# TensorE issues matmuls of ones ahead of its waits for operand stacks and for the first maximum rows

## The chip, the cores and the metric

One Trainium2 chip (trn2), one core. The metric is device time in microseconds (us) of the core, the median of several runs; lower is better.

## The reference

Four layers over x, float32 of shape (2, 512, 128) (2 batches b, 512 tokens, 128 features, 16 heads of 8), with a context of 154 rows per batch. Cut to what is computed:

```python
x = x + L0_xattn(layernorm(x), ctx, pad_mask, sub_mask)  # "cross 0": 16 heads, keys and values from ctx, both masks
x = x + L0_ffn(layernorm(x))   # causal self-attention with normed q and k, then 4 experts, top 2, GELU / SiLU
x = x + L1_xattn(layernorm(x), ctx)                      # "cross 1": 16 query heads, 4 key heads, no mask
x = x + L1_ffn(layernorm(x))   # 8 experts, top 2, and a shared expert, GELU
# each attention:
scores = q @ k.T * scale + mask;  p = softmax(scores);  out = p @ v
```

## The kernel before

**Tiles.** Tokens lie in 8 tiles of 128 (4 per batch). An attention layer is cut into 8 items N of four heads (4 items per batch): items 0 to 7 are cross 0, 8 to 15 the self-attention, 16 to 23 cross 1. So that bf16 matmuls give scores of float32 accuracy, VectorE and ScalarE split each query and key matrix into three bf16 parts (`split`, L1261 to L1263, and `hi_part`, L660), and SyncE copies the parts by DMA into stacks of 96 rows: `QA` for queries, `KS` and `K1` for keys (`stack_dmas`, L401). A stack takes nine DMAs: three for part 0, three for part 1, three for part 2. Ten stacks are made: `SP_K0`, `SP_Q0` (two, one per batch), `SP_K1`, `SP_SELF` (queries and keys of each batch), `SP_Q1` (two).

**An item.** (1) S: `s_job` (L922, with a mask matmul L924 or a causal one L926) computes scores with queries on the partitions; VectorE takes each row's maximum (`reduce`, L1270), splits it and TensorE transposes it (`maxima`, L932); ScalarE copies it (L692), and SyncE writes these "maximum rows" by DMA into three further rows of `QA` (`nrows`, L548). (2) T: `t_job` (L953, masks L955 and L957) computes the scores again with keys on the partitions and the maximum subtracted by those three rows; ScalarE exponentiates (L684). (3) `pass_v` (L976) multiplies by the values, ScalarE copies out (L674), `heads_to_rows` (L986) transposes back, VectorE divides by the denominator.

**Order.** Each engine's order is written out by hand as slots of one head. S of an item runs 6 or 7 slots ahead of its T (`LEAD`). Beside the slots, generators hand in the other layers' work in steps: normalisation and projections of the next layer (`prep_self`, `prep_cross1`), the feed-forward work. TensorE takes its instructions strictly in that order; so a matmul that waits holds all behind it.

**Banks.** S writes PSUM banks 3, 4 and 7 in turn and waits for the maximum of the job three before (`s_max`); T writes banks 0 and 1 in turn and waits for the exponential of the job two before (`probs`).

**The waits that the change touches.** The first S of a batch in a layer (N = 0, 4, 8, 12, 16, 20) waits in `wait_stacked` for the stack of its queries, at N = 8 and 12 for that of its keys too. Two semaphores count a stack's DMAs: `stacked` (parts 0 and 1, six DMAs) and `stacked3` (part 2, three DMAs). The first T of each item waits for its maximum rows (`max_rows`). `ones_b` is a bf16 tile of 128 x 512 ones that VectorE sets at the start (L1501); before, only DMAs read it.

Of the kernel before, what the change touches and what calls it, by code (L numbers as in the profile page):

```python
# [43 lines left out]
P = 128  # L44
B, S, D = 2, 512, 128
# [9 lines left out]
ITEMS = B * QUADS  # L55
# [12 lines left out]
CROSS0, SELF, CROSS1 = range(3)  # L68
# [7 lines left out]
SP_K0, SP_Q0, SP_K1, SP_SELF, SP_Q1 = 0, (1, 2), 3, 4, 8  # L76
N_SPLITS = 10
LATE_PIECES = 4


def columns(names):
# [109 lines left out]
def build(nc, early, late, consts, vecs, bs1, ws2, b2, bs2, bv, rscale, pad_mask, sub_mask, x, out):  # L191
    with ExitStack() as ctx:
# [6 lines left out]
        def sems(name, n):  # L199
            return [sem(f"{name}_{i}") for i in range(n)]  # L200
# [18 lines left out]
        ones_b = sb("ones_b", [P, 512], BF16)  # L219
# [47 lines left out]
        def bank(b, rows=P, n=512, at=0):  # L267
            return PS[0:rows, b, at:at + n]
# [35 lines left out]
        eps_set, consts_cast, pv_cleared = sem("eps_set"), sem("consts_cast"), sem("pv_cleared")  # L304
        vec_scaled = sem("vec_scaled")
        pool_fills = sem("pool_fills")
        ones_ready = sem("ones_ready")
        stack_fill = sem("stack_fill")
        ctx_mm, ctx_v = sem("ctx_mm"), sem("ctx_v")
        mask_ready, maskt_mm, maskt_ready = sem("mask_ready"), sem("maskt_mm"), sem("maskt_ready")  # L310
        stacked = sems("stacked", N_SPLITS)
        stacked3 = sems("stacked3", N_SPLITS)
        var_ready = sems("var_ready", 6)
        rstd_ready = sems("rstd_ready", 6)
        y_normed = sem("y_normed")
# [30 lines left out]
        def s_jobs(layer):  # L346

            if layer == SELF:
                return [((t,), P * (t + 1)) for t in S_ORDER]
            return [((0, 1), SC), ((2, 3), SC)]  # L350

        def t_jobs(layer):

            if layer == SELF:
                return [(j, P, P * j, sum(S - P * i for i in range(j))) for j in range(TB)]
            return [(j, KT, 0, S * j) for j in range(2)]
# [19 lines left out]
        def q_split(layer, b):  # L376

            return (SP_Q0[b], SP_SELF + 2 * b, SP_Q1 + b)[layer]

        def wait_stacked(e, k):  # L380

            e.wait_ge(stacked[k], 16 * 6)
            e.wait_ge(stacked3[k], 16 * 3)

        def stack_dmas(e, k, which):

            if k == SP_K0:
                dst, src, q_side = lambda at: K0[at:STACK:PITCH, :, :], lambda i: parts[:, k % 4, i, 0:B * SC], False
            elif k == SP_K1:
                dst, src, q_side = lambda at: K1[at:STACK:PITCH, :, :], lambda i: parts[0:KV * HD, k % 4, i, 0:B * SC], False  # L390
            else:
                q_side = k < SP_SELF or k >= SP_Q1 or k % 2 == 0
                b = SP_Q0.index(k) if k < SP_SELF else k - SP_Q1 if k >= SP_Q1 else (k - SP_SELF) // 2
                stack = QAv if q_side else KSv
                dst, src = lambda at: stack[at:STACK:PITCH, b, :, :], lambda i: parts[:, k % 4, i, :]
            for part in which:

                e.wait_ge(hi_ready if part == 0 else split_ready, k + 1)
                for other in range(3):
                    at = part * 3 + other if q_side else other * 3 + part  # L400
                    e.dma_start(dst(at), src(part)).then_inc((stacked if part < 2 else stacked3)[k], 16)  # L401

        def run_ffn0(hidden, outputs, attention_slot, gate_work, query_work, ahead=0):

# [465 lines left out]
        def _(pe):  # L870
# [19 lines left out]
            def by_tile(bk, b, w, n):  # L890
# [2 lines left out]
                    last = mm(bank(bk, P, n, n * t), yT[:, S * b + P * t:S * b + P * t + P], w, start=True, stop=True)  # L893
                return last

            def s_job(N, hh, k):
                layer, b, g = place(N)
                h = 4 * g + hh
                if g == hh == k == 0:
                    wait_stacked(pe, q_split(layer, b))  # L900
                    if layer == SELF:
                        wait_stacked(pe, SP_SELF + 2 * b + 1)
                        pe.wait_ge(pool_fills, FILL_ALL)
                        pe.wait_ge(consts_cast, 2)
                    if layer == CROSS1:
                        wait_stacked(pe, SP_K1)
                ts, w = s_jobs(layer)[k]
                sj = s_index(N, hh, k)
                bk = S_BANKS[sj % 3]
                if S_BANKS[sj % 3] == CTX_BANK and sj < 3:  # L910
                    pe.wait_ge(f32_ready, SP_K1 + 1)
                if sj >= 3:
                    pe.wait_ge(s_max, sj - 2)
                for i, t in enumerate(ts):
                    q = QAv[0:STACK, b, h, P * t:P * t + P]
                    if layer == SELF:
                        keys = KSv[0:STACK, b, h, 0:w]
                    elif layer == CROSS0:
                        keys = K0[0:STACK, h, SC * b:SC * b + SC]
                    else:  # L920
                        keys = K1[0:STACK, g, SC * b:SC * b + SC]
                    last = mm(bank(bk, P, w, w * i), q, keys, start=True, stop=layer == CROSS1)  # L922
                    if layer == CROSS0:
                        last = mm(bank(bk, P, w, w * i), ident_b[:, :], msk[:, b, t, :], start=False, stop=True)  # L924
                    if layer == SELF:
                        last = mm(bank(bk, P, P, P * t), ident_b[:, :], causal_b[:, :], start=False, stop=True)  # L926
                last.then_inc(s_mm, 1)
# [6 lines left out]
            def t_job(N, hh, k):  # L934
                layer, b, g = place(N)
                h = 4 * g + hh
                if hh == k == 0:
                    pe.wait_ge(max_rows[N % 2], 16 * (N // 2 + 1))
                    if N == 0:
                        pe.wait_ge(stack_fill, 16 * 4)  # L940
                        pe.wait_ge(maskt_ready, B)
                j, rows, q0, _ = t_jobs(layer)[k]
                tj = t_index(N, hh, k)
                bk = T_BANKS[tj % 2]
                if tj >= 2:
                    pe.wait_ge(probs, tj - 1)
                if layer == SELF:
                    keys = KSv[0:TOP, b, h, P * j:P * j + P]
                elif layer == CROSS0:
                    keys = K0[0:TOP, h, SC * b + CT[j]:SC * b + CT[j] + KT]  # L950
                else:
                    keys = K1[0:TOP, g, SC * b + CT[j]:SC * b + CT[j] + KT]
                last = mm(bank(bk, rows, S - q0, q0), keys, QAv[0:TOP, b, h, q0:S], start=True, stop=layer == CROSS1)  # L953
                if layer == CROSS0:
                    last = mm(bank(bk, rows), ident_b[0:KT, 0:KT], msk_t[:, b, S * j:S * j + S], start=False, stop=True)  # L955
                if layer == SELF:
                    last = mm(bank(bk, rows, P, q0), ident_b[:, :], causal_tb[:, :], start=False, stop=True)  # L957
                last.then_inc(t_mm, 1)
# [220 lines left out]
                    last.then_inc(y1_mm, 1)  # L1179


            pe.wait_ge(in_early, 16)
            mm(bank(0, P, B * SC), W("x0_k"), ctxT, start=True, stop=True).then_inc(ctx_mm, 1)
            mm(bank(CTX_BANK, KV * HD, B * SC), W("x1_k"), ctxT, start=True, stop=True).then_inc(ctx_mm, 1)
# [458 lines left out]
```

## Time and profile before

| | us |
|---|---|
| median of 3 runs | 418.03 (415.35 to 418.58) |
| profiled execution, its own time | 417.97 |
| its span (first to last instruction) | 416.2 |
| TensorE matmuls busy | 341.9 (82%) |
| VectorE busy | 231.5 (56%) |
| ScalarE busy | 216.4 (52%) |
| mean granted TensorE clock | 0.90 of full speed |

The span is cut from one execution; about 1.8 us of the time lie around it. Times below count from the span's start. PE is TensorE (matmuls), PEld its weight loads, DVE VectorE, ACT ScalarE, SPq SyncE's DMA queue. A matmul row's own time holds its pipeline's depth too; what a matmul costs beside its neighbours is the distance of their starts. "Granted clock" 1.00 is 2.4 GHz, 0.50 is 1.2 GHz.

### The profile page before, as it was taken

Reading aid. Unit: us, or ns where it says so; the run is one execution under the profiler, and the core shown is the slowest. Engines: PE = TensorE matmul, PEld = TensorE weight load, DVE = VectorE, ACT = ScalarE, POOL = GpSimd, SP = SyncE. Lnnn points to the kernel's source line nnn. Section 1 sums busy time; section 2 is a strip of 40 time slices with the busy share of each in tenths; the row PEclk is TensorE's granted clock in tenths of the full one; section 3 lists DMA queues with packets and bytes.
Section 4 is the critical chain, followed back from the end, with each engine's and each line's share of the span. In section 5 each row is a group of like instructions: output and inputs, shape, how many; then the busy total and the mean of one; then the engine's idle time right before and its main releaser. Section 6 shows DMA issues by size and latency. Waiting matters only on the chain.

```text
span 416.2 us, 6144 instructions
## 1 busy us (share of the span) xinstructions
PE 341.9 (82%) x2244; PEld 179.5 (43%) x2244; DVE 231.5 (56%) x708; ACT 216.4 (52%) x447; POOL 19.7 (5%) x18
## 2 busy tenths in 40 slices
PE   2576999978717979599988885998877999899796
PEld 0344555543203444244454323473463343433464
DVE  6967556661407679277776303055286666861651
ACT  2241666678601586266656728418504677676531
POOL 9700000000000000000010001000000000000000
PEclk9975999999955699699999999999995589999789
DMA  6333233000430004200000000000300300000000
GB/s 209 94 101 110 74 103 100 5 4 1 128 101 0 1 19 141 74 4 1 3 2 4 2 2 0 0 2 0 113 2 3 115 4 2 3 4 0 0 27 25
DMA packets 17031, 16.42 MB, mean 39 GB/s; under 512 B 2557, under 2 KB 16234, under 8 KB 17002
## 3 DMA queue, kind: packets, MB, share of 16 engines
q1 hardware_dynamic: 17002, 16.04, 12.7%
q8 instruction: 18, 0.29, 0.3%
q14 instruction: 11, 0.09, 0.1%
HBM read 4.78 MB, written 0.52 MB: 13 GB/s over the span
## 4 chain that ended last, share of the span: by engine, by line
PE 57%; DVE 16%; ACT 10%; DMA 7%; SPq 5%; issue 4%; ACTq 0%; DVEq 0%
PE PS L976 11%; PE PS L953 10%; PE PS L922 6%; SPq L401 5%; DVE nmax L1270 4%; PE PS L1102 4%; DMA QA<-nrows 4%; PE PS L1120 3%; PE PS L955 3%; PE PS L986 3%; PE PS L1098 2%; ACT PR L684 2%; PE PS L1174 2%; DVE Y L1251 2%; PE PS L883 2%
## 5 line engine op out<-in xcount | busy, mean ns | idle before, releaser
L1270 DVE TENSOR_REDUCE nmax<-PS 128x2 f32<-128x308 f32 (+4 forms) x256 | 113.3, 479 | 78.2 <-PE PS L926 39.4
L684 ACT ACTIVATE PR<-PS 96x512 f32<-96x512 f32 (+4 forms) x256 | 122.2, 513 | 57.7 <-PE PS L957 32.2
L922 PE MATMUL PS<-KS,QA 96*128 96x154 bf16 (+4 forms) x256 | 66.8, 291 | 16.9 <-issue 10.3
L953 PE MATMUL PS<-QA,KS 99*128 99x512 bf16 (+1 forms) x192 | 64.0, 337 | 14.5 <-DMA QA<-nrows 9.0
L922 PEld LDWEIGHTS PS<-KS,QA 96*128 96x128 bf16 x256 | 26.5, 105 | 53.2 <-DVE nmax L1270 23.8
L976 PE MATMUL PS<-PR,V 96*9 96x512 f32 x256 | 36.0, 637 | 0.6 <-ACT PR L684 0.6
L953 PEld LDWEIGHTS PS<-QA,KS 99*128 99x128 bf16 (+1 forms) x192 | 20.8, 108 | 32.7 <-ACT PR L684 14.4
L926 PE MATMUL PS<-causal_b,ident_b 128*128 128x128 bf16 x128 | 30.5, 239 | 0.0
L674 ACT ACTIVATE O<-PS 128x512 f32<-128x512 f32 x24 | 14.2, 594 | 28.7 <-PE PS L976 28.4
L953 PE MATMUL PS<-QA,K 99*96 99x512 bf16 x64 | 28.1, 457 | 1.2 <-ACT PR L684 1.2
L957 PE MATMUL PS<-causal_tb,ident_b 128*128 128x128 bf16 x128 | 28.2, 222 | 0.0
L1292 DVE RECIPROCAL rden<-PS 128x16 f32<-128x16 f32 x24 | 6.2, 257 | 34.3 <-PE PS L986 34.0
L976 PE MATMUL PS<-PR,VS 128*9 128x512 f32 (+3 forms) x256 | 24.1, 449 | 1.4 <-ACT O L674 1.4
L955 PE MATMUL PS<-msk_t,ident_b 96*96 96x512 bf16 x64 | 25.1, 392 | 0.0
L816 ACT ACTIVATE PR<-PS 128x512 f32<-128x512 f32 x26 | 15.0, 598 | 19.3 <-PE PS L1098 9.7
L924 PE MATMUL PS<-msk,ident_b 128*128 128x154 bf16 x128 | 24.9, 244 | 0.0
L922 PE MATMUL PS<-K,QA 96*128 96x154 bf16 x128 | 21.6, 263 | 4.0 <-issue 1.4
L1472 DVE SCALAR_TENSOR_TENSOR X<-PS,G,X 128x96 f32<-128x96 f32 x32 | 10.2, 318 | 19.9 <-PE PS L1120 19.0
L922 PEld LDWEIGHTS PS<-K,QA 96*128 96x128 bf16 x128 | 12.5, 112 | 18.2 <-issue 7.3
L692 ACT ACTIVATE nrows<-PS 48x128 bf16<-48x128 bf16 x24 | 6.4, 266 | 24.7 <-PE PS L932 24.7
L1098 PE MATMUL PS<-yT,wl 128*128 128x512 f32 x36 | 17.6, 608 | 1.9 <-ACT PR L816 1.9
L1102 PE MATMUL PS<-PR,wl 128*128 128x512 f32 x40 | 18.5, 597 | 0.5 <-ACT PR L816 0.5
(162 smaller groups left out, 462.3 us busy)
## 6 DMA issues: line engine op xcount, KB each, us to landing
QA<-parts SPq DMA_DIRECT2D x54, 128.0 KB
wl<-in_late SPq DMA_DIRECT2D x4, 665.5 KB, 4.1
KS<-parts SPq DMA_DIRECT2D x18, 128.0 KB
KS<-parts SPq DMA_DIRECT2D x9, 77.0 KB
cst<-in_consts SPq DMA_DIRECT2D x1, 552.0 KB, 6.3
X<-in_x SPq DMA_DIRECT2D x2, 256.0 KB, 5.0
out_x<-X SPq DMA_DIRECT2D x2, 256.0 KB, 2.3
QA<-nrows SPq DMA_DIRECT2D x24, 12.0 KB
```

The source lines that it names most:

```text
L401: e.dma_start(dst(at), src(part)).then_inc((stacked if part < 2 else stacked3)[k], 16)
L684: nc.scalar.activation(PRv[0:rows, N % 2, hh, at:at + S - q0], bank(T_BANKS[tj % 2], rows, S - q0, q0), ACT.Exp).then_inc(probs, 1)
L922: last = mm(bank(bk, P, w, w * i), q, keys, start=True, stop=layer == CROSS1)
L924: last = mm(bank(bk, P, w, w * i), ident_b[:, :], msk[:, b, t, :], start=False, stop=True)
L926: last = mm(bank(bk, P, P, P * t), ident_b[:, :], causal_b[:, :], start=False, stop=True)
L953: last = mm(bank(bk, rows, S - q0, q0), keys, QAv[0:TOP, b, h, q0:S], start=True, stop=layer == CROSS1)
L955: last = mm(bank(bk, rows), ident_b[0:KT, 0:KT], msk_t[:, b, S * j:S * j + S], start=False, stop=True)
L957: last = mm(bank(bk, rows, P, q0), ident_b[:, :], causal_tb[:, :], start=False, stop=True)
L976: last = mm(PS[32 * head:32 * head + HD + 1, PV_BANK, q0:S], v, PRv[0:rows, N % 2, head, at:at + S - q0], start=j == 0, stop=j == len(jobs ...
L1098: last = mm(bank(bk), W(w, chunks[0]), yT[:, tokens(b)], start=True, stop=True)
L1102: last = mm(bank(bk), W(w, chunks[i]), HB[:, s, :], start=i == 0, stop=i == len(srcs) - 1)
L1270: nc.vector.tensor_reduce(nmax[:, N % 2, at:at + len(ts)], PS[:, S_BANKS[sj % 3], 0:w * len(ts)].rearrange("p (t k) -> p t k", k=w), AX.X, ...
```

## The change

A helper `keep_busy(bk, n)` issues n bf16 matmuls of 128 x 128 ones by 128 x 512 ones into bank `bk`; nobody reads them, and the next real matmul of the same bank starts afresh (`start=True`). It is called in two places:

- In `s_job`, at the first S of a batch (N = 0, 4, 8, 12, 16, 20): the stack's DMAs are now counted by part on three semaphores, and `wait_stacked_busy` puts 5 such matmuls ahead of the wait for each part: 15 for a stack, 30 at N = 8 and N = 12, where two stacks are waited for. The wait for the bank (`s_max`) now stands ahead of them.
- In `t_job`, at the first T of a layer (N = 0, 8, 16): 6 such matmuls ahead of the wait for the maximum rows, and behind the wait for the bank.

In all 4 x 15 + 2 x 30 + 3 x 6 = 138 matmuls. TensorE also waits once at its start for `ones_b`. The other users of a stack (ScalarE, and TensorE for `SP_K0` and `SP_K1`) wait for three semaphores where they waited for two.

```diff
+FIRST_T_BUSY, STACK_BUSY = 6, 5
-        stacked = sems("stacked", N_SPLITS)
-        stacked3 = sems("stacked3", N_SPLITS)
+        stacked = [sems(f"stacked_{part}", N_SPLITS) for part in range(3)]
         def wait_stacked(e, k):
-            e.wait_ge(stacked[k], 16 * 6)
-            e.wait_ge(stacked3[k], 16 * 3)
+            for part in range(3):
+                e.wait_ge(stacked[part][k], 16 * 3)
...
+            def keep_busy(bk, n):
+                for _ in range(n):
+                    mm(bank(bk), ones_b[:, 0:P], ones_b[:, :], start=True, stop=True)
+
+            def wait_stacked_busy(k, bk):
+                for part in range(3):
+                    keep_busy(bk, STACK_BUSY)
+                    pe.wait_ge(stacked[part][k], 16 * 3)
...
             def s_job(N, hh, k):
                 if sj >= 3:
                     pe.wait_ge(s_max, sj - 2)
+                if g == hh == k == 0:
+                    wait_stacked_busy(q_split(layer, b), bk)
+                    if layer == SELF:
+                        wait_stacked_busy(SP_SELF + 2 * b + 1, bk)
...
             def t_job(N, hh, k):
                 if tj >= 2:
                     pe.wait_ge(probs, tj - 1)
+                if hh == k == 0:
+                    if N == 0:
+                        pe.wait_ge(stack_fill, 16 * 4)
+                        pe.wait_ge(maskt_ready, B)
+                    if N % ITEMS == 0:
+                        keep_busy(bk, FIRST_T_BUSY)
+                    pe.wait_ge(max_rows[N % 2], 16 * (N // 2 + 1))
...
+            pe.wait_ge(ones_ready, 1)
             pe.wait_ge(in_early, 16)
```

The order of instructions shows three of the places. In the changed kernel's rows the lines have moved: L935, L937, L939 are L922, L924, L926 of before, L968, L970, L972 are L953, L955, L957, and L901 is `keep_busy`.

TensorE at the first S of N = 4 (cross 0, second batch), with the semaphores it waits for, before:

```order
L953 MATMUL PS<-QA,KS 96x512 [waits probs]
L955 MATMUL PS<-msk_t,ident_b 96x512
L922 MATMUL PS<-KS,QA 128x154 [waits s_max,stacked3_2,stacked_2]
L924 MATMUL PS<-msk,ident_b 128x154
```

and now (`stacked_0_2` is part 0 of stack 2):

```order
L970 MATMUL PS<-msk_t,ident_b 96x512
L901 MATMUL PS<-ones_b 128x512 [waits s_max]
L901 MATMUL PS<-ones_b 128x512 x4
L901 MATMUL PS<-ones_b 128x512 [waits stacked_0_2]
L901 MATMUL PS<-ones_b 128x512 x4
L901 MATMUL PS<-ones_b 128x512 [waits stacked_1_2]
L901 MATMUL PS<-ones_b 128x512 x4
L935 MATMUL PS<-KS,QA 128x154 [waits stacked_2_2]
L937 MATMUL PS<-msk,ident_b 128x154
```

The bank's wait moved to the first matmul of ones, and 15 of them stand between the T ahead (L970) and the S (L935).

TensorE at the first S of N = 12 (self-attention, second batch), amid the T of N = 10, before:

```order
L953 MATMUL PS<-QA,KS 128x128
L957 MATMUL PS<-causal_tb,ident_b 128x128
L922 MATMUL PS<-KS,QA 128x128
L926 MATMUL PS<-causal_b,ident_b 128x128
L953 MATMUL PS<-QA,KS 128x512
```

and now:

```order
L968 MATMUL PS<-QA,KS 128x128
L972 MATMUL PS<-causal_tb,ident_b 128x128
L901 MATMUL PS<-ones_b 128x512 x30
L935 MATMUL PS<-KS,QA 128x128
L939 MATMUL PS<-causal_b,ident_b 128x128
L968 MATMUL PS<-QA,KS 128x512
```

30 matmuls stand between a T and the S, and the T jobs behind (L968 128x512) stand behind them too.

TensorE at the first T of N = 16 (cross 1, first batch), before:

```order
L922 MATMUL PS<-K,QA 128x154 x10
L953 MATMUL PS<-QA,K 96x512
L922 MATMUL PS<-K,QA 128x154 x2
L953 MATMUL PS<-QA,K 96x512
L883 MATMUL PS<-cst,Y 128x128 x4
```

and now:

```order
L935 MATMUL PS<-K,QA 128x154 x10
L901 MATMUL PS<-ones_b 128x512 x6
L968 MATMUL PS<-QA,K 96x512
L935 MATMUL PS<-K,QA 128x154 x2
L968 MATMUL PS<-QA,K 96x512
L885 MATMUL PS<-cst,Y 128x128 x4
```

6 matmuls stand ahead of the first T; the transposes of the next batch's `Y` (L883, now L885) come two T jobs later.

## Rows read from the trace of the kernel before

**Rows 1.** The page: busy time by engine, and the chain that ended last.

```profile
PE 341.9 (82%) x2244; PEld 179.5 (43%) x2244; DVE 231.5 (56%) x708; ACT 216.4 (52%) x447; POOL 19.7 (5%) x18
...
PE 57%; DVE 16%; ACT 10%; DMA 7%; SPq 5%; issue 4%; ACTq 0%; DVEq 0%
```

**Rows 2.** Windows: length, busy (instructions) PE, PEld, DVE, ACT, POOL, granted clock, DMA, GB/s.

```profile
32.60:42.80 10.20, 7.55 (x41) 5.40 (x41) 6.63 (x20) 2.05 (x4) 0.00 (x0) 0.50 0.29 91
114.50:141.80 27.30, 15.61 (x67) 7.33 (x68) 14.54 (x45) 3.84 (x11) 0.00 (x0) 0.50 0.13 39
312.50:336.40 23.90, 21.61 (x88) 9.79 (x87) 14.55 (x47) 12.62 (x25) 0.00 (x0) 0.50 0.16 51
```

**Rows 3.** Timeline of PE, first S of N = 0, 4, 8, 12, 16, 20.

```profile
26.27 0.23 PE L922 MATMUL PS<-KS,QA 96*128 96x154 bf16 x1 [0.32 <-DMA QA<-parts]
...
56.02 0.23 PE L922 MATMUL PS<-KS,QA 96*128 96x154 bf16 x1
...
123.10 0.27 PE L922 MATMUL PS<-KS,QA 96*128 96x128 bf16 x1 [10.27 <-issue]
...
179.02 0.22 PE L922 MATMUL PS<-KS,QA 96*128 96x128 bf16 x1
...
302.51 0.43 PE L922 MATMUL PS<-K,QA 96*128 96x154 bf16 x4 [1.45 <-issue]
...
336.57 0.30 PE L922 MATMUL PS<-K,QA 96*128 96x154 bf16 x2
```

**Rows 4.** Timeline of PE, two 512-column matmuls in a row, full clock.

```profile
45.70 0.38 PE L953 MATMUL PS<-QA,KS 99*96 99x512 bf16 x1
45.92 0.38 PE L955 MATMUL PS<-msk_t,ident_b 96*96 96x512 bf16 x1
```

**Rows 5.** The chain that ended last, 22 to 39 us: start, us, what.

```profile
22.65 3.48 DMA QA<-parts
...
30.25 0.70 DVE parts L1263
...
34.90 3.29 DMA QA<-nrows
...
38.90 0.43 PE PS L955
```

**Rows 6.** Timeline of PE: first T of N = 0, 8, 16, and the transposes behind it.

```profile
38.23 0.66 PE L953 MATMUL PS<-QA,KS 99*96 99x512 bf16 x1 [2.65 <-DMA QA<-nrows]
...
143.10 0.38 PE L953 MATMUL PS<-QA,KS 99*128 99x512 bf16 x1
...
314.90 0.63 PE L953 MATMUL PS<-QA,K 99*96 99x512 bf16 x1
...
316.46 1.12 PE L883 MATMUL PS<-cst,Y 128*128 128x128 f32 x4 [0.24 <-DVE Y L1251]
```

**Rows 7.** Timeline of DVE in 123 to 143 us: its two longest waits.

```profile
126.41 1.09 DVE L1270 TENSOR_REDUCE nmax<-PS 128x1 f32<-128x384 f32 x3 [1.68 <-PE PS L926]
...
143.30 0.29 DVE L1270 TENSOR_REDUCE nmax<-PS 128x1 f32<-128x128 f32 x1 [1.69 <-PE PS L926]
```

**Rows 8.** Windows, as rows 2: two pieces of back-to-back PE work at half clock.

```profile
331.40:336.40 5.00, 5.00 (x25) 2.50 (x25) 1.81 (x6) 2.39 (x5) 0.00 (x0) 0.50 0.05 14
322.60:327.70 5.10, 4.89 (x22) 2.33 (x19) 4.69 (x14) 4.39 (x8) 0.00 (x0) 0.50 0.31 95
```

**Rows 9.** Timeline of PE: first S of N = 18 and 22, and the projection L1063.

```profile
317.37 0.47 PE L922 MATMUL PS<-K,QA 96*128 96x154 bf16 x2
...
319.88 2.05 PE L1063 MATMUL PS<-yT,wl 128*128 128x512 f32 x2 [0.70 <-ACT nrows L692]
...
349.10 0.30 PE L922 MATMUL PS<-K,QA 96*128 96x154 bf16 x2
```

**Rows 10.** Timeline of SPq: the stack of `SP_Q1` for the second batch.

```profile
323.24 5.93 SPq L401 DMA_DIRECT2D QA<-parts  x9
```

**Rows 11.** Window 180 to 230, as rows 2.

```profile
180.00:230.00 50.00, 45.73 (x441) 24.74 (x438) 37.17 (x114) 31.48 (x85) 1.27 (x1) 1.00 0.01 3
```

More of the change, by code:

```diff
@@ L400, in stack_dmas @@
                     at = part * 3 + other if q_side else other * 3 + part
-                    e.dma_start(dst(at), src(part)).then_inc((stacked if part < 2 else stacked3)[k], 16)
+                    e.dma_start(dst(at), src(part)).then_inc(stacked[part][k], 16)
         def run_ffn0(hidden, outputs, attention_slot, gate_work, query_work, ahead=0):
@@ L898, in s_job @@
                 h = 4 * g + hh
[L899 to L907, printed above, removed]
                 sj = s_index(N, hh, k)
@@ L913, in s_job @@
                     pe.wait_ge(s_max, sj - 2)
+                if g == hh == k == 0:
+                    wait_stacked_busy(q_split(layer, b), bk)
+                    if layer == SELF:
+                        wait_stacked_busy(SP_SELF + 2 * b + 1, bk)
+                        pe.wait_ge(pool_fills, FILL_ALL)
+                        pe.wait_ge(consts_cast, 2)
+                    if layer == CROSS1:
+                        wait_stacked(pe, SP_K1)
+                ts, w = s_jobs(layer)[k]
                 for i, t in enumerate(ts):
@@ L936, in t_job @@
                 h = 4 * g + hh
[L937 to L942, printed above, removed]
                 tj = t_index(N, hh, k)
@@ L946, in t_job @@
                     pe.wait_ge(probs, tj - 1)
+                if hh == k == 0:
[5 more added lines that the diff above has]
+                    pe.wait_ge(max_rows[N % 2], 16 * (N // 2 + 1))
+                j, rows, q0, _ = t_jobs(layer)[k]
                 if layer == SELF:
```

## The prediction

> **What bounds the kernel now.** I read the chain of work that ended last first [rows 1]: TensorE holds 57% of it, VectorE 16%, ScalarE 10%, DMAs and SyncE's queue 12% together. So TensorE is the bound in most stages, and time added to it there is added to the kernel, unless it stood still at that place. The windows of granted clock come next [rows 2]: the clock is at its lower level, 1.2 GHz, in 32.6 to 42.8, in 114.5 to 141.8 and in 312.5 to 336.4 us, and each of these begins after a stretch in which TensorE mostly waited (for maximum rows and VectorE, for the self-attention's stacks, for VectorE). Elsewhere near the change it is 2.4 GHz. In the third TensorE is busy 21.6 of 23.9 us, so there a clock twice as high is worth most; in the second only 15.6 of 27.3 us. Last I looked up the places of the change in the timeline: the six first S of a batch [rows 3] and the three first T of a layer [rows 6]. The bracket behind a row is TensorE's idle time ahead of it. At S it stood still 10.27 us at N = 8, 1.45 us at N = 16 and 0.32 us at N = 0, and not at all at N = 4, 12 and 20: those stacks had landed long before. At T it waited 2.65 us at N = 0, and not at N = 8 and 16.
>
> **The price of one matmul of ones.** The nearest rows are T matmuls of 512 columns in bf16. At full clock L953 starts at 45.70 and L955 at 45.92 [rows 4], so 0.22 us each; at half clock L955 takes 0.43 us in the chain [rows 5]. A weight load stands between those two as well and is hidden, so I take no charge for loads. So 15 cost 3.30 us, 30 cost 6.60 us, 6 cost 1.32 us, or 2.58 us at half clock.
>
> **N = 0, cross 0, 26.3 us.** The stack landed at 22.65 + 3.48 = 26.13 us [rows 5], and TensorE was ready at 26.27 - 0.32 = 25.95 [rows 3]. The 15 matmuls end at 29.25, S starts 3.30 - 0.32 = 2.98 us later. Does that reach the end? Behind S on VectorE stand the first maxima and then the split of the next stack, which ends at 30.95 in the chain [rows 5]; SyncE issues that stack and only then the maximum rows at 34.90. All of it waits for the first S, so the first T moves by 2.98 us too. Its 6 matmuls (2.58 us at half clock) fit into the 2.65 us wait [rows 6] and cost nothing. They close a gap, so the clock should be up again when T begins: 42.80 - 38.23 = 4.57 us of back-to-back work at half clock become about 2.3. Sum: +2.98 - 2.2 = +0.8 us (between -1 and +3).
>
> **N = 4, cross 0, 56.0 us.** No wait, full clock, TensorE without a gap around it. Nothing hides 15 matmuls: +3.30 us.
>
> **N = 8, self-attention, 123.1 us.** 30 matmuls in three plus three groups take 6.6 us of the 10.27 us wait; the last five come after part 1 of the keys has landed and run beside part 2. Cost nothing. The clock should stay up through the wait, so the work of 123.1 to 141.8 us runs at full clock. TensorE's part would halve, but VectorE is busy 14.5 us of these 20 [rows 2] and takes over as the bound: what can be won is what VectorE waited for TensorE, the two longest 1.68 and 1.69 us [rows 7]. I take 3 us, those two rounded down; the ends are 0 (the clock falls again while VectorE works through its part) and 141.8 - 123.1 - 14.5 = 4.2 us (VectorE never waits). The 6 matmuls at its first T, 143.1 us, stand where nothing waited: +1.32. Sum: -1.7 us.
>
> The Trainium skill, page "TensorE: Matmul & The Clock Gate", section "HAM oscillation — how this bites in real kernels", says that a wait for a DMA which is long enough sends the clock to its half level, so that the work behind the wait starts slow each time. The trace agrees: the clock fell at 114.5 us, within the 10.27 us wait, and the S behind it ran at 0.50. By that rule alone the 30 matmuls would be worth half of TensorE's 15.6 busy us, 7.8; by the row of VectorE they are worth 3.
>
> **N = 12, self-attention, 179.0 us.** No wait, full clock, and 30 matmuls: +6.60 us. The T jobs of N = 10 stand behind them in TensorE's queue, so ScalarE and VectorE run dry meanwhile. In 180 to 230 us TensorE is idle 50.0 - 45.7 = 4.3 us in all [rows 11]; those are waits for maximum rows and results which hang on the same delayed work, so they move along. Bounds: +2.3 (all of that idle time taken up) to +6.6; I take +6.6.
>
> **N = 16, cross 1, 302.5 us.** TensorE stood still for 1.45 us before 302.51 [rows 3]. The 15 matmuls take 3.30 and that wait is gone, 3.30 - 1.45 = +1.85 us; the interleaved feed-forward outputs stand behind them. At the first T, 314.9 us, the clock is at half and nothing waits; the transposes behind had 0.24 us to wait [rows 6]: 2.58 - 0.24 = +2.34 us. But here the matmuls may pay. Before, the clock stayed low up to 336.4 us. What brought it back was 5.00 us without a gap, while 4.89 of 5.10 us in 322.6 to 327.7 did not [rows 8]. Before, TensorE worked from 314.90 to 319.18 us (0.70 us ahead of L1063 [rows 9]) with the gap of 0.24 in it; with the 2.58 us it has 6.6 us of work there and no such gap, longer than the stretch that left the clock low. So I expect full clock from about N = 18's first S. Worth: N = 18 and 19 took 336.57 - 317.37 = 19.2 us [rows 3, 9]; N = 20 and 21 at full clock took 349.10 - 336.57 = 12.5 us [rows 3, 9]; and L1063, in the first pair only, would take half of 2.05 us [rows 9]. So 19.2 - 12.5 - 1.0 = 5.7 us: -5.7 (between 0 and half of the 19.2, -9.6).
>
> **N = 20, cross 1, 336.6 us.** TensorE arrives at 336.57 + 1.85 + 2.34 - 5.7 = 335.1. The nine DMAs of its stack start 3.4 us behind L1063 [rows 9, 10], a microsecond less at full clock, so at 323.24 + 4.2 - 1.0 = 326.4; they are issued by 332.4 and the last lands, 3.5 us later as in rows 5, at 335.9. The 15 matmuls cover that and end at 338.4: +3.30 us against the arrival.
>
> The new wait for `ones_b` is met long before the first weights arrive, and a third semaphore instead of two costs nothing that the rows could show.
>
> **Sum.** +0.8 + 3.3 - 1.7 + 6.6 + 1.85 + 2.34 - 5.7 + 3.3 = +10.8 us. Gross, 21.7 us of matmuls on the path stand against 10.9 us given back by the clock. The profiled execution took 417.97 us, a span of 416.2 and 1.8 around it, and the median of the runs is 418.03, so the base is the same: 417.97 + 10.8 = 428.8 us.
>
> **Rivals.**
>
> *The clock does not rise at N = 16 (434.5 us).* Then 5.7 us are missing: 428.8 + 5.7 = 434.5. For it: 4.89 of 5.10 us of work at 322.6 did not raise it. Against it: the stretch at the first T gets longer by half and loses its gap.
>
> *The clock pays for all (416 us, not slower).* The matmuls hold it at 2.4 GHz through all three low stretches, and TensorE is the bound in each of them. Half of its 7.55 + 15.61 + 21.61 = 44.77 busy us [rows 2] comes back, 22.4 us, against 21.7 - 1.3 = 20.4 us (the 6 at N = 16 then run at full clock too): 416.0 us. It decides from 20.4 us given back on. Against it: VectorE's 14.5 us in the second stretch, SyncE's queue in the first. The page named above would have it so where it speaks of matmuls behind waits; it is the rule taken at its full worth.
>
> *Weight loads are not hidden (437 us).* 102 of the 138 matmuls are on the path; a load takes 179.5 / 2244 = 0.08 us in the mean [rows 1], so 8.2 us more: 437.0. Against it: the two rows of the 0.22 us have a load between them.
>
> *The change doesn't do what it says.* At N = 4, 12 and 20 that is so already: there is no wait to fill, and 13.2 us are spent. It is in the forecast.
>
> **How the numbers follow.** A chance of 0.52 for the forecast, 0.25 for no rise at N = 16, 0.13 for the clock that pays for all, 0.05 for the loads, 0.05 for what lies between or beyond. 1% of the time is 4.2 us, about what a measurement of this kernel can tell from no change. The forecast's own range is 424 to 433: N = 8 by 2 us either way, N = 0 by 2, N = 12 by -4.3. The range with the rivals is 419 to 437; it leaves out most of the clock that pays for all and half of the loads. Slower by over 1% (above 422.2): 0.52 + 0.25 + 0.05 and most of the rest, 0.86. Within 1%: 0.09, most of the third case; faster 0.05.
>
> **What would show it.** In the changed trace: 15 matmuls of ones with starts 0.22 us apart ahead of N = 4 and 20, 30 ahead of N = 12, with no idle time between; S of N = 8 not later than before against its last key DMA; granted clock 1.00 through 114 to 125 and in the shifted 123 to 142; VectorE without the waits of rows 7; a granted clock that rises shortly behind the first T of N = 16, and N = 18 and 19 in some 13.5 us. Wrong would be: N = 12's S not 6 us later against the T ahead of it; a low clock behind N = 16's T; a distance of 0.3 us or more between matmuls of ones; or a clock that falls soon after 123 us.

## The result, and the profile after

The changed kernel takes 432.06 us (median of 5 runs, 430.34 to 434.06) against 418.03 us (413.95 to 420.55): ratio 1.038, 95% interval 1.033 to 1.043. It is 14 us slower; 10.8 were forecast. The ratio is taken from the fast executions alone, which leaves out the 420.55 us, so it lies a little above 432.06 / 418.03 = 1.034. Timed once more in a later call (e8) it took 433.78 us, ratio 1.044 (1.039 to 1.049).

The page's summary of its profiled execution (433.61 us, span 431.8):

```profile
PE 364.3 (84%) x2373; PEld 190.0 (44%) x2382; DVE 231.9 (54%) x708; ACT 215.5 (50%) x447; POOL 19.7 (5%) x18
...
PE 57%; DVE 15%; ACT 10%; DMA 7%; SPq 6%; issue 4%; ACTq 0%; DVEq 0%
...
L901 PE MATMUL PS<-ones_b 128*128 128x512 bf16 x129 | 31.2, 391 | 3.1 <-DMA KS<-parts 2.1
```

Against [rows 1], TensorE's busy time grew by 22.4 us, VectorE and ScalarE did the same work, and the chain kept its shares. The third row is the 138 matmuls of ones (129 have a record). That row's 3.1 us is the idle time of TensorE just ahead of one of them. It doesn't tell how many of them stood in a real wait; that is read place by place below.

The timeline of TensorE around the matmuls of ones, at N = 4, N = 12, N = 16 (S, then T) and N = 20. Where one record is missing the group counts 14 or 29:

```profile
56.33 3.18 PE L901 MATMUL PS<-ones_b 128*128 128x512 bf16 x14
59.35 0.23 PE L935 MATMUL PS<-KS,QA 96*128 96x154 bf16 x1
...
184.65 6.42 PE L901 MATMUL PS<-ones_b 128*128 128x512 bf16 x29
190.91 0.22 PE L935 MATMUL PS<-KS,QA 96*128 96x128 bf16 x1
...
314.67 3.19 PE L901 MATMUL PS<-ones_b 128*128 128x512 bf16 x14
317.69 0.43 PE L935 MATMUL PS<-K,QA 96*128 96x154 bf16 x4
...
330.52 2.22 PE L901 MATMUL PS<-ones_b 128*128 128x512 bf16 x5 [0.22 <-issue]
332.57 0.38 PE L968 MATMUL PS<-QA,K 99*96 99x512 bf16 x1
...
348.56 3.18 PE L901 MATMUL PS<-ones_b 128*128 128x512 bf16 x14
351.58 0.30 PE L935 MATMUL PS<-K,QA 96*128 96x154 bf16 x2
```

These answer to [rows 3]. No bracket stands ahead of any S: TensorE runs through the matmuls of ones and starts S when they are done. From first record to S it is 3.02 us for 14 matmuls, 6.26 for 29 and 3.02 for 14: 0.216 us each, 3.24 us for 15 and 6.48 for 30.

At N = 8, where a wait was to be filled, and in what followed:

```profile
116.33 4.26 PE L901 MATMUL PS<-ones_b 128*128 128x512 bf16 x19 [0.16 <-issue]
121.39 1.25 PE L901 MATMUL PS<-ones_b 128*128 128x512 bf16 x5 [0.80 <-DMA KS<-parts]
123.99 1.25 PE L901 MATMUL PS<-ones_b 128*128 128x512 bf16 x5 [1.34 <-DMA KS<-parts]
126.01 0.23 PE L935 MATMUL PS<-KS,QA 96*128 96x128 bf16 x1 [0.77 <-DMA KS<-parts]
...
133.27 0.28 PE L935 MATMUL PS<-KS,QA 96*128 96x256 bf16 x1 [2.32 <-DVE nmax L1286]
...
136.15 0.39 PE L935 MATMUL PS<-KS,QA 96*128 96x256 bf16 x1 [0.82 <-DVE nmax L1286]
...
145.30 1.24 PE L901 MATMUL PS<-ones_b 128*128 128x512 bf16 x5
146.38 0.38 PE L968 MATMUL PS<-QA,KS 99*128 99x512 bf16 x1
```

The 10.27 us wait of [rows 3] is now four short ones, and S starts as soon as the last keys have landed: free, as forecast. But TensorE, now at full clock, is further ahead of VectorE: the same S that waited 1.73 us for it before waits 2.32 us, and a microsecond later the clock falls. It is back at about 144.7 us, so the matmuls of ones ahead of the first T (145.30) are 0.216 us apart, at full clock. VectorE's two waits of [rows 7] are these now:

```profile
127.91 2.59 DVE L1286 TENSOR_REDUCE nmax<-PS 128x1 f32<-128x384 f32 x6 [0.61 <-PE PS L939]
...
145.28 0.29 DVE L1286 TENSOR_REDUCE nmax<-PS 128x1 f32<-128x128 f32 x1 [2.65 <-PE PS L939]
```

The first shrank from 1.68 to 0.61 us, the second grew from 1.69 to 2.65. Five of the windows of lower clock, from N = 8 to N = 16 (columns as in [rows 2]; the cuts are near the edges, so 0.51 to 0.55 means almost all at half):

```profile
134.20:144.50 10.30, 8.96 (x31) 4.31 (x32) 7.33 (x24) 3.53 (x10) 0.00 (x0) 0.52 0.01 1
171.80:182.00 10.20, 5.80 (x29) 2.80 (x30) 1.71 (x4) 1.75 (x4) 0.00 (x0) 0.51 0.15 44
253.70:257.10 3.40, 3.32 (x13) 1.40 (x14) 0.45 (x2) 0.00 (x0) 0.00 (x0) 0.54 0.00 0
267.30:270.80 3.50, 3.19 (x5) 0.82 (x5) 2.48 (x11) 3.39 (x9) 1.00 (x1) 0.55 0.00 0
328.80:332.20 3.40, 2.51 (x8) 1.11 (x10) 3.18 (x13) 0.50 (x2) 0.00 (x0) 0.54 0.02 4
```

Against [rows 2], the stretch at N = 8 shrank from 27.3 to 10.3 us and that at N = 16 from 23.9 to 3.4; two new ones stand in the feed-forward work, and the one behind T of N = 10 is 10.2 us, where it was 6.8 (169.1 to 175.9). The mean granted clock rose from 0.90 to 0.948; worked out from it and the spans, the time at half clock fell from 2 x 0.100 x 416.2 = 83 us to 2 x 0.052 x 431.8 = 45 us, and the kernel got slower.

Where the 15.6 us between the two spans came from, as differences of the starts of the first S jobs of items (us). "Again" is the changed kernel's second profiled execution, span 435.1:

| step | before | after | difference | again | forecast |
|---|---|---|---|---|---|
| start to N = 0 | 26.27 | 28.80 | +2.5 | +4.5 | +3.0 |
| N = 0 to 4 | 29.75 | 30.55 | +0.8 | +0.9 | +1.1 |
| N = 4 to 8 | 67.08 | 66.66 | -0.4 | -0.9 | 0 |
| N = 8 to 10 | 26.34 | 26.71 | +0.4 | +2.1 | -1.7 |
| N = 10 to 12 | 29.58 | 38.19 | +8.6 | +8.3 | +6.6 |
| N = 12 to 16 | 123.49 | 126.78 | +3.3 | +3.3 | +1.9 |
| N = 16 to 20 | 34.06 | 33.89 | -0.2 | +0.1 | -0.1 |
| N = 20 to the end | 79.63 | 80.22 | +0.6 | +0.6 | 0 |

### The profile page after: what moved, and what is told of

Same layout as the page of the kernel before. It is cut to its first block, busy times and chain, and to the rows that moved or that the text cites. A ratio compares the mean times of both kernels' runs of the same rounds, so it can differ in the third digit from the quotient of the medians.

```text
span 431.8 us, 6410 instructions
## 1 busy us (share of the span) xinstructions
PE 364.3 (84%) x2373; PEld 190.0 (44%) x2382; DVE 231.9 (54%) x708; ACT 215.5 (50%) x447; POOL 19.7 (5%) x18
## 4 chain that ended last, share of the span: by engine, by line
PE 57%; DVE 15%; ACT 10%; DMA 7%; SPq 6%; issue 4%; ACTq 0%; DVEq 0%
PE PS L991 9%; PE PS L968 8%; SPq L403 6%; PE PS L935 5%; PE PS L901 5%; DMA QA<-nrows 5%; DVE nmax L1286 4%; PE PS L1117 4%; ACT PR L686 3%; PE PS L1135 3%; PE PS L1113 3%; PE PS L970 2%; PE PS L1189 2%; DVE Y L1267 2%; PE PS L1001 2%
## 5 line engine op out<-in xcount | busy, mean ns | idle before, releaser
L968 PE MATMUL PS<-QA,KS 99*128 99x512 bf16 (+1 forms) x192 | 63.1, 333 | 14.1 <-DMA QA<-nrows 8.7
L935 PE MATMUL PS<-KS,QA 96*128 96x154 bf16 (+4 forms) x256 | 64.2, 280 | 8.6 <-DVE nmax L1286 7.3
L935 PEld LDWEIGHTS PS<-KS,QA 96*128 96x128 bf16 x256 | 25.7, 101 | 43.1 <-DVE nmax L1286 25.5
L968 PEld LDWEIGHTS PS<-QA,KS 99*128 99x128 bf16 (+1 forms) x192 | 20.6, 107 | 32.3 <-ACT PR L686 17.1
L991 PE MATMUL PS<-PR,V 96*9 96x512 f32 x256 | 33.5, 595 | 0.6 <-ACT PR L686 0.6
L901 PE MATMUL PS<-ones_b 128*128 128x512 bf16 x129 | 31.2, 391 | 3.1 <-DMA KS<-parts 2.1
L939 PE MATMUL PS<-causal_b,ident_b 128*128 128x128 bf16 x128 | 29.4, 231 | 0.0
L972 PE MATMUL PS<-causal_tb,ident_b 128*128 128x128 bf16 x128 | 28.3, 223 | 0.0
L968 PE MATMUL PS<-QA,K 99*96 99x512 bf16 x64 | 23.7, 391 | 3.1 <-ACT PR L686 1.7
L970 PE MATMUL PS<-msk_t,ident_b 96*96 96x512 bf16 x64 | 24.3, 379 | 0.0
L937 PE MATMUL PS<-msk,ident_b 128*128 128x154 bf16 x128 | 24.1, 238 | 0.0
L901 PEld LDWEIGHTS PS<-ones_b 128*128 128x128 bf16 x138 | 13.6, 102 | 19.1 <-DMA KS<-parts 3.1
L935 PE MATMUL PS<-K,QA 96*128 96x154 bf16 x128 | 18.7, 234 | 3.1 <-DVE nmax L1286 1.7
L1113 PE MATMUL PS<-yT,wl 128*128 128x512 f32 x36 | 19.5, 664 | 1.9 <-ACT PR L818 1.9
L1488 DVE SCALAR_TENSOR_TENSOR X<-PS,G,X 128x96 f32<-128x96 f32 x32 | 10.2, 318 | 19.9 <-PE PS L1135 19.0
```

Source lines behind the costliest of these rows:

```text
L901: mm(bank(bk), ones_b[:, 0:P], ones_b[:, :], start=True, stop=True)
L991: last = mm(PS[32 * head:32 * head + HD + 1, PV_BANK, q0:S], v, PRv[0:rows, N % 2, head, at:at + S - q0], start=j == 0, stop=j == len(jobs ...
L1113: last = mm(bank(bk), W(w, chunks[0]), yT[:, tokens(b)], start=True, stop=True)
```

## The experiments

Times are medians; ratios are to the kernel before on the same chip, with their 95% intervals. A kernel's executions spread by 3 to 15 us from the lowest to the highest (the kernel before: 413.0 to 428.2 us over all calls), so steps between first S jobs are read beside the times.

In e1 to e7 and e12 the two constants of the changed kernel become tables by item, and the helper takes its count from them; e9, e10 and e11 are built on the kernel before.

**Only where something was waited for (e1).**

```diff
-FIRST_T_BUSY, STACK_BUSY = 6, 5
+FIRST_T_BUSY, STACK_BUSY = {0: 6, 8: 6, 16: 6}, {0: 5, 8: 5, 16: 5}
```

> The matmuls of ones at N = 4, 12 and 20 (15, 30 and 15, where no stack was waited for) are left out; those at N = 0, 8 and 16 and the six at the first T jobs stay. Theory (matmuls ahead of a stack that has landed are paid in full): 60 x 0.216 = 13.0 us go, 432.1 - 13.0 = 419.1 us, within 1% of before. Rival (part of them is taken up by later waits, and the clock gains little): 424 to 426. Rival (they held the clock up for what follows): the low stretches get longer than in the changed kernel, 422 or more.

Measured: 422.94 us, ratio 1.015 (1.009 to 1.021). The steps ending at N = 4 and at N = 12 are 27.47 and 29.31 us, 3.1 and 8.9 less than in the changed kernel. So the greater part of the loss is at N = 4, 12 and 20; but about 6 us stay, and 422.94 is 3.8 us above the 419.1 of the theory. 4.0 us lie before N = 0, where executions differ in themselves: in e2, with no matmul of ones there, S of N = 0 started at 29.65 us as well, since its stack landed later. And N = 16 to 20 takes 34.73 us, 0.8 more than in the changed kernel, though the 3.24 us of N = 20 are gone: with the same matmuls of ones at N = 16 the clock rose at 325.2 us and fell again from 332.0 to 342.2. At N = 8 nothing was won either (12.64 us to N = 9). So it is the second rival, more low clock than in the changed kernel and 422 us or more, that came true in this run, and the theory's 419.1 did not: the mean clock of the profiled execution is 0.930, against 0.948 and 0.941.

**Only where nothing was waited for (e2).**

```diff
-FIRST_T_BUSY, STACK_BUSY = 6, 5
+FIRST_T_BUSY, STACK_BUSY = {}, {4: 5, 12: 5, 20: 5}
```

> Matmuls of ones only at N = 4, 12 and 20, none elsewhere. Theory: before + 13.0 = 431 us, with the low stretches of before. Rival (taken up by later waits): 424 to 427.

Measured: 432.04 us, ratio 1.036 (1.028 to 1.044), some 15 us. The step from N = 10 to 12 is 36.09 us, 6.5 more than before, and no idle time stands between the matmuls of ones and S at any of the three places. The theory holds in the time: 13.0 us, nothing absorbed by later waits. Its second half, the low stretches of before, does not: the one at N = 16 lasts from 326.5 to 336.8 us, 10.3 us where it was 23.9, so N = 16 to 20 takes 34.18 us with the 3.24 us of N = 20 in it. Together with e1 it gives more than the whole (1.036 + 0.015 against 1.038 to 1.044), within the intervals.

**Only N = 8 (e3).**

```diff
-FIRST_T_BUSY, STACK_BUSY = 6, 5
+FIRST_T_BUSY, STACK_BUSY = {}, {8: 5}
```

> Only the 30 matmuls of ones at N = 8. Theory (the clock stays up through the wait, falls again when TensorE waits for VectorE, and what was won is lost up to the first T): S of N = 9 comes 1.5 to 2.5 us earlier than in before, S of N = 10 at most 2 us earlier; time 416 to 418. Rival (the prediction's: full clock up to 142 us, 3 us won): 415. Rival (nothing won, since VectorE bounds all of it): S of N = 9 not earlier, 418.

Measured: 419.63 us, ratio 1.005 (0.999 to 1.010). The step from N = 8 to 9 is 10.75 us against 12.63, 1.9 us won, and to N = 10 24.13 against 26.34; in its timeline:

```profile
130.00 0.28 PE L935 MATMUL PS<-KS,QA 96*128 96x256 bf16 x1 [2.32 <-DVE nmax L1286]
...
132.89 0.39 PE L935 MATMUL PS<-KS,QA 96*128 96x256 bf16 x1 [1.10 <-DVE nmax L1286]
...
133.95 0.61 PE L935 MATMUL PS<-KS,QA 96*128 96x512 bf16 x1
```

The same 2.32 us wait for VectorE, and behind the next one a 512-column S takes 0.61 us, at half clock. The steps are as the theory had them (2.2 us at N = 10, where it had at most 2); the time is 1.6 us above its range and shows no gain.

**Only the first T of N = 16 (e4).**

```diff
-FIRST_T_BUSY, STACK_BUSY = 6, 5
+FIRST_T_BUSY, STACK_BUSY = {16: 6}, {}
```

> Only the 6 matmuls of ones ahead of the first T of N = 16. Theory (they bring the clock up some 18 us earlier): 2.3 us paid at half clock, about 5 us won back between N = 18 and N = 20: 415 to 416 us, with granted clock 1.00 from about 320 us. Rival (it was the phase of the clock, or the 15 matmuls at the first S of N = 16, which raised it in the changed kernel): the clock stays low up to about 336 us and the time is 419 to 421.

Measured: 422.15 us, ratio 1.013 (1.006 to 1.020). The timeline and windows of its trace:

```profile
315.72 2.34 PE L901 MATMUL PS<-ones_b 128*128 128x512 bf16 x5 [0.22 <-issue]
```

```profile
313.50:320.30 6.80, 5.41 (x20) 3.17 (x22) 4.83 (x20) 1.93 (x5) 0.00 (x0) 0.50 0.01 2
320.30:327.10 6.80, 4.55 (x25) 2.05 (x23) 4.40 (x10) 5.39 (x11) 0.00 (x0) 1.00 0.11 29
327.10:337.40 10.30, 10.30 (x46) 4.31 (x46) 5.08 (x16) 5.28 (x11) 0.00 (x0) 0.50 0.30 98
```

The clock does rise at 320.3 us, shortly behind the matmuls (the clock's column, 0.50 and then 1.00). But at full clock TensorE is busy only 4.55 of 6.80 us (its longest waits there are 0.89 and 0.99 us for ScalarE), and then the clock falls again for 10.3 us. From N = 17 to N = 20 it takes 26.72 us against 26.22: of the 2.58 us paid 2.1 came back, no more. Neither expectation is right: the clock rose early, and the time is above the 419 to 421 of the rival. That time isn't the work of these matmuls alone, as the version without any (e5, below) was timed as long in another call.

**Without the matmuls at the first T (e6).**

```diff
-FIRST_T_BUSY, STACK_BUSY = 6, 5
+FIRST_T_BUSY, STACK_BUSY = {}, {0: 5, 4: 5, 8: 5, 12: 5, 16: 5, 20: 5}
```

> The changed kernel without the 18 matmuls of ones at the first T of N = 0, 8 and 16; the 120 at the first S stay. Theory (those at N = 8 and 16 stand where nothing waited and give little back): 1.3 to 2.6 us less at N = 8, 0 to 2 us less at N = 16, nothing at N = 0, so 2 to 4 us faster than the changed kernel run in the same call. Rival (the prediction's: they bring back the clock at N = 16, worth 5.7 us): 1 to 3 us slower than the changed kernel.

Measured: 434.68 us, ratio 1.045 (1.040 to 1.050), beside 433.78 for the changed kernel in the same call: no difference. The steps show why. Without them N = 8 to 10 takes 24.80 us, 1.9 to 3.6 less, of which 1.3 are the six themselves; N = 10 to 12 and N = 12 to 16 take 36.22 and 125.15, 1.7 to 2.0 and 1.6 less; N = 0 to 4 takes 33.41, 2.8 more, and N = 16 to 20 36.74, 2.6 to 2.9 more, with a low clock from 324 to 348 us. These effects cancel; I had expected it to be 2 to 4 us faster. At N = 16 the rival, which was the prediction's argument, is borne out.

**No matmul of ones at all (e5, and again as e12).**

```diff
-FIRST_T_BUSY, STACK_BUSY = 6, 5
+FIRST_T_BUSY, STACK_BUSY = {}, {}
```

> The changed kernel's code with no matmul of ones anywhere: three semaphores for a stack, the bank's wait ahead of the stack's, the wait for the ones. Theory (all of the change's cost and gain is in the matmuls): 1.00 of before within 0.5%, some 417 us. Rival (the semaphores or the moved waits cost, which would explain why the matmuls at N = 8 alone and at N = 16 alone were timed 0.5 to 1.3% slower than before while their profiled spans were 413.4 and 416.9 us): 419 to 422.

Measured: 422.39 us, ratio 1.013 (1.008 to 1.019). That spoke for the rival, so the two halves of the structure were taken apart, on the kernel before: the semaphores by part (e9), and the order of the waits (e10).

```diff
-        stacked3 = sems("stacked3", N_SPLITS)
+        stacked = [sems(f"stacked_{part}", N_SPLITS) for part in range(3)]
```

> The kernel before with one edit: a stack's DMAs are counted by part on three semaphores instead of two, and whoever waited for two waits for three. No wait is moved and no matmul added. If this is what made the version without any matmul of ones 1.3% slower than before: 420 to 423 us. If not: 415 to 418, as before in the same call.

```diff
+                if sj >= 3:
+                    pe.wait_ge(s_max, sj - 2)
                 if g == hh == k == 0:
                     wait_stacked(pe, q_split(layer, b))
...
-                if sj >= 3:
-                    pe.wait_ge(s_max, sj - 2)
```

> The kernel before with the waits in the changed kernel's order (the bank ahead of the stack in S, the bank ahead of the maximum rows in T, the ones at the start), two semaphores for a stack, no matmul added. If the moved waits made the version without ones 1.3% slower: 420 to 423 us. If neither this nor the semaphores do, both are 415 to 418, and the 1.3% was the way that the low stretches of the clock fell in those executions.

Measured: 417.14 us, ratio 1.003 (0.999 to 1.007), and 418.37 us, ratio 1.0045 (1.000 to 1.009). Two windows of e9's trace, without any matmul of ones, answer to the third row of [rows 2]:

```profile
315.10:325.30 10.20, 8.04 (x29) 4.05 (x28) 6.49 (x26) 4.70 (x10) 0.00 (x0) 0.50 0.01 3
325.30:340.00 14.70, 12.50 (x89) 4.90 (x88) 10.53 (x30) 10.88 (x23) 0.00 (x0) 1.00 0.26 83
```

The low stretch lasts 10.2 us here, where it lasted 23.9. Then the version without ones once more:

> The changed kernel's code without any matmul of ones, once more, on another call. The three semaphores alone were timed at 1.003 and the moved waits alone at 1.0045 of before. If the structure costs in itself (both together): 1.010 to 1.016 again, 421 to 423 us, with a mean clock of 0.90 or less. If the first 1.0133 was how the low stretches fell on that chip: 1.00 to 1.007, 417 to 419 us.

Measured: 419.54 us (12 runs), ratio 1.000 (0.995 to 1.005). So this comparison shows no cost of the structure, and the first 1.013 (6 runs) goes with how the low stretches fell in those runs: the mean granted clock was 0.88 to 0.90 in them, and 0.92 in most of the kernel before. The two profiled executions of this one kernel show it: e5's has one low stretch more, 368.9 to 375.8 us, and its step from N = 20 to the end is 82.42 us against 79.49 in e12, 2.9 of the 3.0 us between their spans (421.0 and 418.0). The 95% intervals of the two comparisons don't overlap, so an interval of one comparison is too narrow for this kernel. Whether the chip has a part in it, as the two were timed on different ones, was not tested.

**The changed kernel again (e8).** No edit.

> The changed kernel once more, to have it on the same chip as the others and to see how its low stretches fall in another execution. Theory (13.0 us for N = 4, 12 and 20 in every execution; the rest, the low stretches, differs between executions by 2 to 3 us): 430 to 434 us; the steps from S to S at N = 4, 12 and 20 as in the first execution within 0.1 us. Rival (the low stretches fall the same way each time): all steps alike within 0.3 us.

Measured: 433.78 us (431.53 to 436.84). Its steps stand in the table above. The matmuls at N = 4, 12 and 20 are 0.216 us apart as before, but the steps with them differ by 0.1, 0.3 and 0.3 us, where 0.1 was expected; the start and N = 8 to 10 differ by 2.0 and 1.7 us. The low stretches of 254 and 267 us, the long one at N = 10 and the short one at N = 16 are there both times, so they belong to this kernel more than I expected. What differs most is N = 8:

```profile
127.61 0.29 PE L935 MATMUL PS<-KS,QA 96*128 96x128 bf16 x1 [1.16 <-DMA KS<-parts]
...
127.80 0.63 PE L935 MATMUL PS<-KS,QA 96*128 96x512 bf16 x1
```

```profile
127.40:134.20 6.80, 6.47 (x31) 3.02 (x32) 3.81 (x9) 0.60 (x1) 0.00 (x0) 0.50 0.00 0
```

The 30 matmuls stood in the wait as in the first execution, and the clock fell all the same, as S began (the 512-column S takes 0.63 us, 0.38 in the first). N = 8 to 9 took 12.64 us, as before: nothing was won. Of the six profiled executions with 30 matmuls in groups at N = 8 the clock stayed up for 7 to 9 us behind S of N = 8 in three (the first of the changed kernel, e3, e6: 10.7 us to N = 9) and fell at S of N = 8 in three (this one, e1, e7: 12.6 us).

**Matmuls only in real waits (e7, e11).** e7 is built on the changed kernel, e11 on the kernel before with its two semaphores; in its first T of an item the bank's wait stands ahead, as in the changed kernel. The edit of e11:

```diff
+GAP_S = {(8, 0, 0): 44, (8, 2, 3): 9, (8, 3, 3): 4, (17, 2, 1): 4}
+GAP_MAX, GAP_T = {16: 3}, {10: 18}
...
             def s_job(N, hh, k):
+                keep_busy(T_BANKS[0], GAP_S.get((N, hh, k), 0))
...
             def maxima(N):
+                keep_busy(T_BANKS[0], GAP_MAX.get(N, 0))
...
+                    keep_busy(bk, GAP_T.get(N, 0))
                     pe.wait_ge(max_rows[N % 2], 16 * (N // 2 + 1))
...
+            keep_busy(T_BANKS[0], 5)
             pe.wait_ge(y_used, NT)
```

> Matmuls of ones only where TensorE stood still in before, and no more than fit: 30 at the first S of N = 8; 9 and 4 ahead of two S jobs of N = 8 that wait for VectorE; 18 ahead of the first T of N = 10, which waits 4.7 us for its maximum rows; 5, 3 and 4 in three waits for VectorE between S of N = 16 and N = 17; those in waits for VectorE write a T bank that nobody uses then. Theory (in a real wait they are free and the clock stays up): no low stretch in 122 to 170 nor at 312 to 336 us; S of N = 8 to S of N = 10 in 23 us or less (26.3 before), N = 17 to N = 20 in 19 to 21 us (26.2 before); 408 to 411 us, 1.5 to 2% faster than before. Rival (VectorE and the DMAs bound these stages whatever the clock): 415 to 418.

> Matmuls of ones in the real waits only, as in the run with gaps filled, on the two semaphores of before, and 44 of them in one piece (9.5 us) ahead of all waits at the first S of N = 8, into a T bank. Theory (a real wait costs nothing to fill, and the clock stays up for what follows): 408 to 413 us, at a mean granted clock of 0.94 or more. Rival (the clock gives back too little, or falls all the same at the next wait for VectorE): 415 to 418, as before.

Measured: e7 416.12 us, ratio 0.995 (0.991 to 1.000); e11 414.44 us (12 runs, 410.32 to 418.70), ratio 0.994 (0.989 to 0.998), the only versions timed below the kernel before. Both are less than 1% away from it, nearer than the 1.3% by which the comparisons e5 and e12 of one kernel differ, so the times alone don't show a gain. e7 missed its theory in its profiled execution (418.01 us): the clock fell from 122.6 to 129.4 us, as S of N = 8 began behind matmuls in groups, and from 317.1 to 334.2; N = 8 to 10 took 24.63 us and N = 17 to 20 24.86. In e11's profiled execution (410.32 us, span 408.4) the timeline of TensorE in the waits of N = 8, and the window of 100 to 180 us:

```profile
112.82 9.44 PE L903 MATMUL PS<-ones_b 128*128 128x512 bf16 x43 [0.16 <-issue]
122.71 0.22 PE L932 MATMUL PS<-KS,QA 96*128 96x128 bf16 x1 [0.45 <-issue]
...
127.69 1.89 PE L903 MATMUL PS<-ones_b 128*128 128x512 bf16 x8
129.96 0.28 PE L932 MATMUL PS<-KS,QA 96*128 96x256 bf16 x1 [0.37 <-DVE nmax L1284]
```

```profile
100.00:180.00 80.00, 70.09 (x490) 33.48 (x489) 48.38 (x129) 40.14 (x95) 0.00 (x0) 1.00 0.19 61
```

The clock is full from 100 to 180 us. N = 8 to 10 takes 22.74 us (26.34 before), N = 10 to 12 28.23 (29.58), N = 16 to 20 29.98 (34.06); N = 12 to 16 takes 1.6 us more (125.07), with the two low stretches that the changed kernel has in the feed-forward work. The profiled time is 7.7 us below that of before, but it is the lowest of 12; the median over them gives 2.5 us and stays above the 408 to 413 expected. The mean clock of the 12 runs is 0.933 to 0.978, in ten of them the 0.94 or more that was expected, and doesn't order their times: the run with 0.978 took 414.39 us.

## Why the prediction came out as it did

Direction and range held; the measured 14.0 us are more than 10.8, and the steps show which terms were off.

- **The price of one matmul.** 0.22 us forecast, 0.216 measured, with weight loads hidden. The rival with unhidden loads is out.
- **N = 4, 12, 20.** 3.3, 6.6 and 3.3 forecast, 3.24, 6.48 and 3.24 measured, in the trace and, alone, in time (e2: +15 us, between 11.5 and 18, for 13.0). That is the heart of the result, and this part was right: 60 of the 138 matmuls stand where nothing was waited for.
- **N = 0.** S came 2.5 us later in one execution and 4.5 in the other (3.0 forecast); the stack's landing alone moves it by up to 3 us (e2), so this part is consistent and no more. And the T behind gave back about 2.4: N = 0 to 4 without the 3.24 is 27.3 to 27.5 us with the six matmuls at T (after, again, e1), 30.2 without them (e6). Forecast 2.2.
- **N = 8: the step that failed.** The wait hid all 30, as I wrote, and in the first execution the clock stayed up through it. But "the work of 123.1 to 141.8 us runs at full clock" did not come true: the clock fell at about 134.5 us, a microsecond after TensorE had waited 2.32 us for VectorE. I had named this as the end of the term ("the clock falls again while VectorE works through its part") and then taken 3 us, from two waits of VectorE of which one shrank by 1.1 us and the other grew by 1.0. Of the 1.9 us won up to N = 9, 1.0 went back ahead of the first T, where the projection L1040 ran mostly at half clock (3.48 us, 2.52 before); the six matmuls of the first T cost 1.3 us at full clock, as forecast. So -0.9 + 1.3 = +0.4, where -3 + 1.3 = -1.7 was forecast. In the second execution the clock fell as S of N = 8 began, nothing was won at N = 9, and the step is +2.1. The 30 matmuls alone give -2.2 (e3); in e11's profiled execution, with the wait at S of N = 8 filled in one piece and TensorE's waits for VectorE filled too, the clock stays up and 3.6 us are won. That the waits for VectorE made the clock fall rests on that comparison. The two differences of e11 were not taken apart; e7, which fills the waits for VectorE but leaves the 30 in groups, lost the clock at S of N = 8 and won 1.7 us.
- **N = 12 and N = 16: two terms too small.** 2 us more at N = 10 to 12: the wait at T of N = 10 is 5.95 us (4.66 before) and more work ran at half clock behind it. 1.4 us more at N = 12 to 16, where two low stretches are new. e2 and e6 have neither. That the two stretches are worth this is shown by e11: it has no matmul of ones between N = 12 and 16, has them at the same places of the work (63.1 and 76.7 us behind S of N = 12), and takes 125.07 us, 1.6 more than before. What moved them was not tested; that they come from the shift of the work against the clock is argued, not shown.
- **The clock at N = 16.** The clock rose at 332.5 us, as the six matmuls ended, and the sum to N = 20 was -0.2 and +0.1 against -0.1. N = 17 to 20 takes 20.2 and 20.5 us without what the matmuls of ones cost (2.58 and 3.24 us), 6.0 and 5.8 less than before; 5.7 were forecast. That is right in both executions of the changed kernel, and e6 bears it out, but the argument behind it is not: the same six matmuls gave back 1.9 us in e1 and 2.1 in e4, where the clock fell again, and in e9 and e10, which have none at all, the clock rose by itself at about 325 us, and N = 17 to 20 took 23.0 us instead of 26.2. I had read 5.00 us of work without a gap as what brings the clock back; in e9 TensorE was busy 8.04 of 10.20 us before it rose. The low stretch of 24 us, which I took for a property of the kernel, is there in before, e3, e5, e6 and e12, and lasts 10 us in e2, e9 and e10. So that the size came out so well is in part luck.
- **The clock that pays for all.** It did not: the mean clock went up from 0.90 to 0.948, the time by 3.4% all the same. That much of the low clock before stood where VectorE, ScalarE or a DMA was the bound is shown for N = 8 alone; for the other stretches it is argued.
- **The windows of low clock.** Two readings of the windows of before were wrong. The clock is low near the change in two more stretches, just ahead of N = 0 and of N = 12, and two of the three that I named do not begin after a stretch in which TensorE mostly waited:

```profile
18.90:25.70 6.80, 4.58 (x21) 3.02 (x22) 3.79 (x18) 1.92 (x4) 0.00 (x0) 0.50 0.43 137
22.00:32.60 10.60, 7.52 (x58) 4.98 (x58) 6.33 (x22) 4.07 (x7) 0.00 (x0) 0.82 0.36 104
169.10:175.90 6.80, 4.28 (x19) 1.39 (x20) 0.89 (x2) 1.09 (x2) 0.00 (x0) 0.50 0.12 41
302.50:312.50 10.00, 7.80 (x73) 7.01 (x73) 8.18 (x27) 0.27 (x1) 0.00 (x0) 1.00 0.01 2
```

It was busy 7.52 of 10.60 us ahead of the first and 7.80 of 10.00 ahead of the third. Of the three, only the one at N = 8 begins within a long wait; the one at 169.1 us, which I left out, begins within the 4.66 us wait ahead of the first T of N = 10.

The Trainium skill's rule (page "TensorE: Matmul & The Clock Gate", section "HAM oscillation — how this bites in real kernels"), that work behind a long wait for a DMA starts slow, agrees with the trace of the kernel before (10.27 us, and half clock behind it). With the wait filled in groups, S behind it ran at 1.00 in three of six executions and at 0.50 in the other three, and the clock also fell where no wait was long, at 134.5 us. What a faster clock is worth behind the wait is told by the other engines' rows.

## What to carry to other kernels

Fill a wait only where the trace of this very place shows one, and no longer than it: in program order on TensorE each extra matmul in front of a landed operand is paid in full (0.216 us for 512 columns at full clock). Then ask who takes over at full clock; if that engine makes TensorE wait again, the clock can fall there, and only part of what the first filling could give is won (2.2 us at N = 8 in e3, 3.6 in e11). And judge a change of the clock by several executions: in one of them the low stretches may lie otherwise than in the next.

## What the runs showed of the hardware that was not expected

- The same kernel's time varies with where its low stretches fall: the kernel before took 413.0 to 428.2 us, one and the same version without ones was timed at 1.013 and 1.000 of it.
- A stretch of low clock can follow one in which TensorE mostly worked: 4.55 of 6.80 us ahead of the second low stretch in e4, 7.80 of 10.00 ahead of that at N = 16 before.
- The same 30 matmuls in the same wait were followed by full clock in three executions and by half clock in three (N = 8).
